# Two attention layers on eight cores: GpSimd's memsets moved, one root on ScalarE, an early Exp load and a bfloat16 mask

### What is the reference?

```python
# layer 0: causal softmax over 1024 keys
scores = jnp.einsum('bqhd,bkhd->bhqk', q, k) * scale
mask = jnp.tril(jnp.ones((Tc, Tc), dtype=bool))
scores = jnp.where(mask[None, None], scores, jnp.finfo(scores.dtype).min)
w = jax.nn.softmax(scores, axis=-1)
out = jnp.einsum('bhqk,bkhd->bqhd', w, v).reshape(Bc, Tc, Dc)
x2 = out @ out_W + out_b + residual
h = _layernorm(x2, ln2_g, ln2_b)
mlp = jax.nn.gelu(h @ mlp_W1 + mlp_b1, approximate=False) @ mlp_W2 + mlp_b2
return x2 + mlp
...
# layer 1 starts with a norm of x, then a convolution over the sequence and q, k, v
def _layernorm(x, axis=-1, eps=1e-05):
    m = jnp.mean(x, axis=axis, keepdims=True)
    v = jnp.var(x, axis=axis, keepdims=True)
    return (x - m) / jnp.sqrt(v + eps)
...
xc = jax.lax.conv_general_dilated(xc, conv_w, window_strides=(1, 1), padding=((1, 1), (1, 1)), ..., feature_group_count=d)
```

### Which lines change?

Six things are done. GpSimd's two memsets of the second attention's buffers (`va[1]`, `qslot[1]`) also wait for the first step of the convolution of block 0 and of block 1. The selection of the core's own rows moves from there to behind the first peak split. Block 1's inverse root of the layer change becomes a Sqrt on ScalarE and a reciprocal on VectorE, with the Sqrt table asked for behind the first slot; the slots 1 and 2 are evicted ahead of the root. The Exp table is asked for behind the queries' first part. The last two steps of `split_rest` become one subtraction that writes bfloat16. The causal mask and its identity are bfloat16 copies, made by GpSimd.

```diff
+        mask_b = sb("mask_b", [P, P], BF16)
...
             def layer1_norm(s):
                 if s == 0:
                     dve.wait_ge(S["glu_done"], 2 * FC)
-                normalise(s, x_of[s], lambda j: stage[:, s, tile(j)], "l_rs", s + 1, "l_n")
+                    normalise(s, x_of[s], lambda j: stage[:, s, tile(j)], "l_rs", s + 1, "l_n")
+                else:
+                    first_norm(s, x_of[s], lambda j: stage[:, s, tile(j)], 5, "l_n")
...
                 link(v.tensor_copy(parts[:, 1, at], rest))
-                link(v.tensor_tensor(rest, rest, parts[:, 1, at], ALU.subtract))
-                v.tensor_copy(parts[:, 2, at], rest).then_inc(S[done], 1)
+                v.tensor_tensor(parts[:, 2, at], rest, parts[:, 1, at], ALU.subtract).then_inc(S[done], 1)
...
-                link(v.tensor_scalar(y_t[:, a:b], x3_t[:, a:b], col("conv", 1), None, ALU.mult))
+                v.tensor_scalar(y_t[:, a:b], x3_t[:, a:b], col("conv", 1), None, ALU.mult).then_inc(S["conv_scaled"], 1)
+                dve.wait_ge(S["conv_scaled"], s + 1)
...
                 if qt == 0:
+                    pe.wait_ge(S["consts"], 6)
...
-                mm(ps[:, qt // 4, m:m + P], ident, cst[:, CST["mask"]:CST["mask"] + P], start=False,
-                   stop=True).then_inc(S["s_ready"], 1)
+                mm(ps[:, qt // 4, m:m + P], ident_b[:, :], mask_b[:, :], start=False, stop=True).then_inc(S["s_ready"], 1)
...
-            def root(s, n):
-                act.wait_ge(S["var_ready"], n)
+            def root(s, n, ready="var_ready"):
+                act.wait_ge(S[ready], n)
                 fn(sd[:, s, :], mv[:, s, :, 1], ACT.Sqrt, bias=eps0).then_inc(S["sd_ready"], 1)
...
             values(0)
-            fill_slots(0, FIRST_SLOTS)
+            fill_slots(0, 1)
+
+            fn(warm, eps0, ACT.Sqrt)
+            fill_slots(1, 3)
+            root(1, 2, "l_var")
+            fill_slots(3, FIRST_SLOTS)
             norm_turned(1)
             first_keys(1)
...
             fn(q_parts[:, 0, :], ps[:, 0, OWN:2 * OWN], ACT.Copy).then_inc(S["q_hi_kept"], 1)
+            fn(warm, eps0, ACT.Exp)
             fill_slots(FIRST_SLOTS, FIRST_SLOTS + 3)
...
             g.tensor_copy(ident_b[:, :], ident).then_inc(S["consts"], 1)
+            g.tensor_copy(mask_b[:, :], cst[:, CST["mask"]:CST["mask"] + P]).then_inc(S["consts"], 1)
...
             pool.wait_ge(S["av_ready"], KT)
+            pool.wait_ge(S["conv_scaled"], 1)
             g.memset(va[1], 1.0).then_inc(S["values_set"], 1)
-            inverse_root(1, "l_var", 2, EPS0, "l_rs")
 
             pool.wait_ge(S["m2_ready"], BLOCKS)
+            pool.wait_ge(S["conv_scaled"], 2)
             g.memset(words(qslot[1]), 0.0).then_inc(S["slots_set"], 1)
...
-            link(g.tensor_scalar(x1_own, chunk(0), pick(0), None, ALU.mult))
-            for j in range(1, CHUNKS):
-                link(g.tensor_scalar(term, chunk(j), pick(j), None, ALU.mult))
-                ins = g.tensor_tensor(x1_own, x1_own, term, ALU.add)
-                if j < CHUNKS - 1:
-                    link(ins)
-            ins.then_inc(S["x1_own_ready"], 1)
+
+            def own_rows():
+                link(g.tensor_scalar(x1_own, chunk(0), pick(0), None, ALU.mult))
+                for j in range(1, CHUNKS):
+                    link(g.tensor_scalar(term, chunk(j), pick(j), None, ALU.mult))
+                    ins = g.tensor_tensor(x1_own, x1_own, term, ALU.add)
+                    if j < CHUNKS - 1:
+                        link(ins)
+                ins.then_inc(S["x1_own_ready"], 1)
...
             for n in range(ALL_G):
                 split(n)
+                if n == 0:
+                    own_rows()
```

More of the change, by code:

```diff
@@ L304, in build @@
             "l_var l_rs l_n l_t_psum l_t_kept own_ready lk_ready lq_ready lv_ready k_hi_kept q_hi_kept k_parts_kept own_psum slots_ready slots_kept picked own_t_psum "
-            "q_parts_kept lv_kept xb_ready conv_done bk_ready bq_ready "
+            "q_parts_kept lv_kept xb_ready conv_scaled conv_done bk_ready bq_ready "
             "bv_ready bk_kept bq_kept bv_kept x1_own_ready slots_set values_set "
```

### What did one profiled run look like?

One profiled execution on the slowest core, in us unless ns is written; L12 is line 12 of the kernel. 1 busy time (PEld: TensorE's weight loads), 2 busy tenths in 40 slices (PEclk: granted clock), 3 DMA queues, 4 the chain that ended last, 5 costly groups with the idle time before them and its releaser, 6 DMA issues.

```text
span 332.8 us, 4779 instructions; the slowest of 8 cores (328.5 to 332.8 us)
## 1 busy us (share of the span) xinstructions
PE 293.0 (88%) x1761; PEld 165.7 (50%) x1776; DVE 199.8 (60%) x357; ACT 198.5 (60%) x366; POOL 46.6 (14%) x85
## 2 busy tenths in 40 slices
PE   8779978978899999887966889999999989989992
PEld 3345544535445554873652335544344443448991
DVE  4559796896805301277358687588888995514214
ACT  2078995694346448114534685667777889884440
POOL 0074011000003204160280101011011102000001
PEclk9799999999999999997999999999999999999997
DMA  7984002000001100017000035110100000000000
GB/s 175 320 208 92 21 11 83 0 0 2 0 0 45 51 0 0 3 17 235 3 0 0 0 83 173 40 13 10 15 11 2 3 1 3 0 2 1 2 0 16
DMA packets 10951, 13.67 MB, mean 41 GB/s; under 512 B 5160, under 2 KB 7728, under 8 KB 10544
## 3 DMA queue, kind: packets, MB, share of 16 engines
q1 hardware_dynamic: 10928, 13.37, 15.0%
HBM read 12.86 MB, written 0.46 MB: 40 GB/s over the span
## 4 chain that ended last, share of the span: by engine, by line
PE 54%; DVE 21%; ACT 15%; issue 4%; DMA 2%; POOL 2%; SPq 1%; POOLq 0%; DVEq 0%; ACTq 0%
PE ps L776 8%; PE ps L1036 6%; PE ps L1058 6%; ACT qk L1424 6%; PE ps L1072 5%; DVE neg_m L623 4%; PE ps L1192 4%; PE ps L1141 4%; PE ps L769 3%; PE ps L846 3%; DMA wf<-in_wf 2%; PE ps L783 2%; DVE stage L378 2%; PE ps L883 2%; DVE big L505 2%
## 5 line engine op out<-in xcount | busy, mean ns | idle before, releaser
L623 DVE TENSOR_REDUCE neg_m<-ps 128x1 f32<-128x1024 f32 x64 | 75.8, 1220 | 16.7 <-PE ps L1036 16.6
L1424 ACT ACTIVATE qk<-ps 128x512 f32<-128x512 f32 (+1 forms) x128 | 73.0, 600 | 16.9 <-PE ps L1058 16.5
L776 PE MATMUL ps<-we,wf 128*128 128x512 f32 x128 | 57.5, 594 | 2.1 <-ACT we L1241 2.1
L776 PEld LDWEIGHTS ps<-we,wf 128*128 128x128 f32 x128 | 23.3, 190 | 27.1 <-issue 26.5
L1058 PE MATMUL ps<-qslot,kslot 128*128 128x256 bf16 x128 | 24.6, 275 | 1.4 <-issue 0.9
L1058 PE MATMUL ps<-qk,kslot 128*128 128x256 bf16 x128 | 23.0, 275 | 0.4
L1036 PE MATMUL ps<-kslot,qslot 128*128 128x512 bf16 x57 | 17.3, 380 | 4.0 <-DVE neg_m L623 2.3
L1058 PEld LDWEIGHTS ps<-qslot,kslot 128*128 128x128 bf16 x128 | 10.1, 97 | 21.1 <-ACT qk L1424 9.5
L1072 PE MATMUL ps<-qk,wf 128*32 128x256 f32 x256 | 20.5, 391 | 0.0
L1459 ACT ACTIVATE qk<-ps,cols 128x256 f32<-128x256 f32 x32 | 13.0, 477 | 12.3 <-PE ps L1141 12.3
L1487 POOL TENSOR_SCALAR sd<-mv 128x4 f32<-128x4 f32 (+1 forms) x6 | 2.1, 346 | 130.0 <-DVE mv L373 129.9
(11 more groups left out here) (232 smaller groups left out, 493.5 us busy)
## 6 DMA issues: line engine op xcount, KB each, us to landing
we<-in_L_ffn_We SPq DMA_DIRECT2D x2, 1024.0 KB, 7.4
wf<-in_wf SPq DMA_DIRECT2D x1, 1280.0 KB, 17.7
rot<-in_rot SPq DMA_DIRECT2D x1, 1024.0 KB, 12.7
wf<-in_wf SPq DMA_DIRECT2D x1, 1024.0 KB, 15.6
w<-in_w SPq DMA_DIRECT2D x1, 960.0 KB, 10.2
we<-in_sel_k SPq DMA_DIRECT2D x1, 768.0 KB, 4.2
we<-in_sel_q SPq DMA_DIRECT2D x1, 768.0 KB, 4.2
w<-in_w SPq DMA_DIRECT2D x1, 580.0 KB, 22.1
```

Source lines behind the costliest of these rows:

```text
L623: v.tensor_reduce(neg_m[:, g % 2, at:at + 1], pair, AX.X, ALU.max, negate=True).then_inc(S["ring_free"], 1)
L776: ins = mm(ps[:, bank, :], wf[:, at:at + P], src[:, blk(fc)], start=fc == 0, stop=fc == FC - 1)
L1424: fn(probs_of(a, step, par * 2 * OWN, 2 * OWN), ps[:, score_bank(n), :], ACT.Exp, scale=HEAD_SCALE[a]).then_inc(S["probs_done"], 1)
```

### How fast was the old version?

| what | value |
|---|---|
| time, median of 3 runs | 334.58 us (333.73 to 334.61) |
| profiled execution, its own time | 334.62 us |
| span of the slowest core in the profile | 332.8 us (cores: 328.5 to 332.8 us) |
| TensorE matmuls busy | 293.0 us, 88% of the span |
| VectorE busy | 199.8 us, 60% |
| ScalarE busy | 198.5 us, 60% |
| GpSimd busy | 46.6 us, 14% |
| chain that ended last, by engine | TensorE 54%, VectorE 21%, ScalarE 15% |

### Faster or slower?

New time over old: 0.9755, so faster.

The changed kernel takes 326.65 us (median of 4, 325.88 to 327.13) against 334.25 us for the kernel before (median of 4): a recorded ratio of 0.9755, 95% interval 0.9718 to 0.9792; the quotient of the two medians is 0.9773, inside that interval. The profiled execution took 327.01 us; the span of its slowest core is 325.2 us, and the cores lie between 322.5 and 325.2 us, closer together than before (328.5 to 332.8 us).

A forecast was written before the change was run, and what follows sets the result against it. Between the layers no engine is full, so the wait that ends last counts; the long loops behind are TensorE-bound and start earlier. Gains 1.7 + 1.5 + 1.6 + 0.7 + 1.2 + 0.8 = 7.5 us give 327.1 us, range 324.8 to 330.0.

The forecast's parts named there:

- The first wait: Between the layers, block 1's MLP norm: with GpSimd's memset moved, TensorE gets the norm before its queue empties, 1.7 us gained.
- The clock behind it: After TensorE's pause, 3.6 us run at a granted clock of 0.57; unbroken work should keep full clock, 1.5 us gained.
- Block 1's norm at the change of layers: Norm ending 1.92 us after TensorE's queue ran dry; losing the second memset and GpSimd's slow root gains 1.6 us.
- the charge of 0.3 us for the root between ScalarE's evictions: Block 1's norm: ScalarE's root, placed between two evictions, costs them some 0.3 us, within the 1.6 us term.
- The split's last cast: Key split loses its last cast of 0.83 us; 0.7 us counted, since the Exp load may delay an eviction.
- The early load of the Exp table: Load of 1.28 us ahead of the first softmax step moves into an idle stretch, 1.2 us gained.
- The masks: Eight masks, sixteen partly overlapping passes of 275 ns, become eight cheaper ones; about 0.8 us reaches the path, an estimate.
- The way to end slower: GpSimd's 6 to 7 us own-row work holds VectorE's peak searches, clock and norms give nothing: about 336.5 us; slower, chance 0.02.
- both norms: Block 1's MLP norm (the first wait, 1.7 us) and block 1's norm between the layers (1.6 us).

### Why was the prediction right in size, and where its terms were off?

The prediction was 327.1 us and the measured time 326.65 us. The main cause is the one that it named: in the kernel before, GpSimd cleared a buffer for 3.51 us beside VectorE's tensor_scalar steps, which then took 4.01 us instead of 1.1 us, and TensorE, which takes its work in a fixed order, stood still for them for 1.72 us. With the memsets alone put back into the changed kernel the time rose to 330.37 us; with GpSimd's part of the change alone (memsets and own rows moved) the kernel before fell from 334.25 to 329.08 us, two thirds of the whole gain. That the memset holds this form of VectorE's work, and not any work, was shown by writing the same arithmetic as a scalar_tensor_tensor with the memset left in place: 1.14 us beside it, and 329.32 us in all.

The Trainium skill, page "SBUF — State Buffer", section "Who interferes with whom", states that copy, cast and tensor_scalar can take the port pair which VectorE shares with GpSimd, so that the later of the two waits for the other's whole instruction, and that an operation with two SBUF inputs is in GpSimd's way only where GpSimd reads SBUF. The runs agree for the memset, which only writes: 4.01 us for tensor_scalar and 1.14 us for scalar_tensor_tensor beside it. Taken one by one in the kernel before, the first of the four tensor_scalar steps began 0.15 us behind the memset's start and ended 0.08 us behind its end; the third and the fourth then took 0.33 us each:

```profile
146.33 3.51 POOL L1508 MEMSET big<- 128x4096 bf16 x1
146.48 3.44 DVE L378 TENSOR_SCALAR stage<-big,mv,rs 128x128 f32<-128x128 f32 x1 [1.31 <-POOL rs L1488]
...
149.91 0.33 DVE L378 TENSOR_SCALAR stage<-big,mv,rs 128x128 f32<-128x128 f32 x1
```

Beside GpSimd's own tensor_scalar the measurement differs from this page of the Trainium skill, as far as GpSimd's recorded spans go, which are rough. A VectorE cast that began 0.25 us into one of 1.00 us took 0.50 us, against 0.43 us without GpSimd's work beside it, and ended before it:

```profile
171.98 1.00 POOL L1519 TENSOR_SCALAR big<-big,cst 128x256 f32<-128x256 f32 x1
172.24 0.50 DVE L576 CAST big<-stage 128x512 bf16<-128x512 f32 x1
```

Point by point:

- *The first wait, 1.7 us, from the memset beside the MLP's norm of block 1.* Right: the stretch from block 0's residual sum to the MLP's transposes fell by 1.89 us on every core.
- *The clock behind it, 1.5 us.* The fall was read rightly on the slowest core (1.42 us there), but it was wrong as a saving: net, 0.3 us were left on the slowest core. In the kernel before, three cores lost 1.4 to 1.7 us in the MLP's product, five lost 0.85 to 1.0 us behind block 1's norm (one core both), and one neither. After the change none loses it there, but four cores, the slowest among them with 1.1 us, lose 0.7 to 1.1 us at the start of the peak search (VectorE's search for the softmax's maxima), where none did before. The traces of all six kernels go the same way. In the two with the wait in place nine of 16 cores lost clock in the MLP's product and none at the peak search; in the four without it none of 32 did in the MLP's product and ten at the peak search. The prediction read one core's fall as if the pause caused it everywhere, and did not ask where the clock would fall next. Why one core loses it and the next does not stays open.
- *Block 1's norm at the change of layers, 1.6 us.* It gave 2.04 us. Of the charge of 0.3 us for the root between ScalarE's evictions little was seen: TensorE stands 0.18 us ahead of one slot product (the products that spread the split keys and queries), and its transposes follow the last of them without idle time. The prediction gave the root and the second memset as one term; with the root left on GpSimd and the memsets and own rows moved, 1.61 of the 2.04 us were there already, about 0.4 us of it from the own rows and not the memset.
- *The split's last cast, 0.7 us.* The sum was right, 0.73 us, the reason half wrong: that cast took 0.83 us because GpSimd's own-row work (its selection of the core's rows) ran beside it, and 0.43 us without. Moving the own rows was worth 0.47 us, the shorter split 0.37 us, and 0.11 us came off because the split began later behind the transposes.
- *The early load of the Exp table, 1.2 us.* This is a step that failed in size: it gave 0.4 us. The load left the path (0.80 us at the first exp, which then waits for TensorE's scores), but its new place was no idle stretch: the evictions of the next slot products wait behind it, and the stretch with those evictions grew by 0.26 us. The loop behind it ran 0.15 us longer. With the early load taken out again all three went back.
- *The masks, 0.8 us.* 0.6 us between the first and the last mask: eight matmuls of 219 ns for sixteen of 275 ns.
- *The way to end slower*, own-row work that holds the peak searches: it did not happen. The searches take a median of 1224 ns before and after, with GpSimd's own-row work now beside some of those that follow the first eight. Its price of about 336.5 us does not follow from its terms: without the clock and both norms 0.7 + 1.2 + 0.8 = 2.7 us of the gain are left, and with 6 to 7 us lost 334.6 us become 337.9 to 338.9 us.

The terms that every core shows add up to 5.7 us, against 6.0 us for the same terms in the prediction. The rest of the 7.6 us was not isolated by a run of its own; the traces of the two profiled executions give 0.3 us of it to the clock between the layers and 1.6 us to the way to the first causal mask. That part is taken for chance: the slowest core before had also a stretch at a granted clock of 0.67 between 10 and 15 us and reached that mask 2.5 us behind the median core. The changed kernel with the memsets put back and the kernel before with the other norm form each had such a core too (0.68 and 0.70 in the same stretch), so it comes with the change and without it. That the sum of 7.5 us lies so close to 7.6 us is therefore luck in part: the Exp load gave 0.8 us less than predicted and the clock 1.2 us less, and the late core (1.6 us) and the two norms (0.6 us more than predicted) made up for it. In the mean of the eight cores the two profiled executions differ by 6.6 us (330.4 to 323.8 us).

### What carries over to other kernels?

When an operation takes several times longer in one place than elsewhere, look in the timeline at what GpSimd does in that microsecond: a memset that nobody waits for can sit in front of the chain that everyone waits for. Move it beside work of another form, or change the form of the held operation; both gave about 5 us here. Cut a change into stretches between fixed instructions on all cores before the slowest core's clock is explained: stretches that agree to 0.1 us on eight cores are the change; what differs from core to core here was the clock and the time at which a core came to the stretch, and the clock may fall again later.

### What was not expected of the hardware?

The same program with the same pauses lost its clock on some cores and not on others in one execution (three, five and one of eight), and where one pause was removed it fell behind a later, unchanged one: 0.54 at the start of the peak search, 1.1 us lost on a core. Ten of the 32 cores without the first pause showed that, and none of the 16 with it. And a scalar_tensor_tensor with a broadcast second tensor costs as much as the tensor_scalar it replaces at this size: 1.14 against 1.11 us for four tiles of 128 columns.
